# Gated cross-attention and expert FFN layer: setup of the expert, W_i, W_o and W_f weights moved among steps and engines

## The diff under test

The loads of the expert's matrices and of W_i are issued ahead of V's weights and of the first statistics input. W_i and W_f get a buffer each. The lora means, the centring and the split of the lora matrices are done ahead of the steps; two pieces of the fold stand ahead of the values product of step 1, two behind its second scores. GpSimd makes the step weights (`lora_step`). The high and low parts of W_i and W_f are made in two halves each, the scale of W_o and W_f is part of the same instructions, and W_f moves from step 3 to step 2. The statistics of the first layernorm are taken one step later for every group.

```diff
@@ sync: order of the first loads
             sp.dma_start(w_raw["k"], ...).then_inc(setup_k, 16)
+            sp.dma_start(XL[:, 0, :, :], xt_v[0]).then_inc(xt_loaded[0], 16)
             sp.dma_start(w_raw["q"], ...).then_inc(setup_q, 16)
...
+            sp.dma_start(wi_raw[:, :, :], ...).then_inc(setup_wi, 16)
+            sp.dma_start(w_raw["v"], ...).then_inc(setup_v, 16)
+            sp.dma_start(XS[:, 0, :, :], x_v[0]).then_inc(x_loaded[0], 16)
+            sp.wait_ge(bias_row_ready, 1)
...
+            load_mask(0, 0)
+            sp.dma_start(XS[:, 1, :, :], x_v[1]).then_inc(x_loaded[1], 16)
...
+            load_mask(1, 1)
+            sp.dma_start(wf_raw[:, :, :], ...).then_inc(setup_wf, 16)
@@ gpsimd
+            def expert_step_weights():
+                pool.wait_ge(setup_lora, 16 * 11)
+                pool.wait_ge(setup_gates, 96)
+                nc.gpsimd.tensor_scalar(ls_flip, ls_raw, flip[:, 0:1], None, ALU.mult).then_inc(step_split, 1)
+                pool.wait_ge(step_split, 1)
+                nc.gpsimd.tensor_copy(lora_step[:, :], ls_flip).then_inc(step_split, 1)
+                pool.wait_ge(step_split, 2)
+                for n, rows in enumerate((slice(32, 64), slice(96, 128))):
+                    nc.gpsimd.tensor_tensor(lora_step[rows, :], ls_flip[rows, :], lora_step[rows, :].bitcast(F32),
+                                            ALU.subtract).then_inc(step_split, 1)
+                    pool.wait_ge(step_split, 3 + n)
...
                 if near[0]:
                     query_input_low(near[0])
+                if isinstance(i, int) and first == 0:
+                    expert_step_weights()
...
+                if near[0]:
+                    first_deviation(near[0])
                 if near[1]:
-                    first_deviation(near[1])
                     context_low(near[1])
@@ scalar
+            def hidden_weights_high(f):
+                act.wait_ge(w0_ready, 2 * f + 2)
+                act.activation(wi[0][:, :, 512 * f:512 * f + 512], wi_raw[:, :, 512 * f:512 * f + 512], ACT.Copy
+                               ).then_inc(wi_hi, 1)
+            def output_weights_high():
+                act.wait_ge(setup_o, 16)
+                act.activation(w_attn["o"][0][:, :, :], w_raw["o"], ACT.Copy, scale=tanh_g[:, 0:1]).then_inc(o_split, 1)
+            def ffn_weights_high(h):
+                act.wait_ge(setup_wf, 16)
+                act.wait_ge(gate_math, 5)
+                act.activation(wf[0][:, 4 * h:4 * h + 4, :], wf_raw[:, 4 * h:4 * h + 4, :], ACT.Copy,
+                               scale=ffn_gate[:, 0:1]).then_inc(wf_hi, 1)
...
+  step 1: hidden_weights_high(0) after exps(0, 0); output_weights_high() after exps(0, 1);
+          hidden_weights_high(1) after queries_high
+  step 2: ffn_weights_high(0) after exps(0, 0); ffn_weights_high(1) after exps(0, 2)
@@ vector
             split_low(w_attn["q"], w_raw["q"], q_split)
+            centre_lora_row()
+            centre_lora()
+            split_lora()
             for early in range(-2, LOOP_FROM):
                 if early == 1:
+                    dve.wait_ge(step_split, 4)
+                    first_expert(0)
                     dve.wait_ge(v_split, 1)
...
+  step 1: hidden_weights_low(0) after row_maxima(0, 3); first_expert(1) after row_maxima(1, 0);
+          output_weights_low() after row_maxima(1, 3); hidden_weights_low(1) after queries_low
+  step 2: ffn_weights_low(0) after row_maxima(0, 3); ffn_weights_low(1) after row_maxima(1, 3)
...
-                if near[2]:
-                    first_statistics(near[2])
+                if near[1]:
+                    first_statistics(near[1])
@@ tensor
             def first_expert_start():
                 pe.wait_ge(setup_wi, 16)
                 pe.wait_ge(la_centre, 3)
+                pe.wait_ge(la_ready, 1)
+                first_expert(o_bank, 0, 0)
+                first_expert(i_bank[1], 1, 0)
+                pe.wait_ge(w0_ready, 2)
+
+            def first_expert_rest():
+                pe.wait_ge(q_lo, 1)
+                first_expert(y_bank, 0, 1)
                 pe.wait_ge(k_lo, 2)
...
+            lora_means()
             for early in range(-2, LOOP_FROM):
...
                 if early == 1:
+                    first_expert_start()
                     pe.wait_ge(v_split, 2)
```

More of the change, by code:

```diff
@@ L127, in flamingo_layer @@
         bias_row = sb("bias_row", [H, 2 * SEQ])
-        ffn_stage = sb("ffn_stage", [P, FCH * D])
+        wi_raw = sb("wi_raw", [P, DC, DFF])
+        wf_raw = sb("wf_raw", [P, FCH, D])
         XS = sb("XS", [P, 2, GB, D])
@@ L205, in flamingo_layer @@
         lora_split = sem("lora_split")
+        step_split = sem("step_split")
         x_loaded = [sem("x_loaded0"), sem("x_loaded1")]
@@ L267, in flamingo_layer @@
         PARTS = ((1, 0), (0, 1), (0, 0))
-        wi_raw = ffn_stage[:, :].rearrange("p (c f) -> p c f", c=DC)
-        wf_raw = ffn_stage[:, :].rearrange("p (f d) -> p f d", f=FCH)
         w_raw = {n: PT[:, m, :].rearrange("p (c d) -> p c d", c=DC) for m, n in enumerate("qkv")}
         w_raw["o"] = hf[:, 0, :].rearrange("p (c d) -> p c d", c=DC)
+        ls_flip = T[:, 1, 0:2, :, :].rearrange("p a i k -> p (a i k)")
         ls_raw = r1[:, :, :].rearrange("p a b -> p (a b)")
@@ L320, in _, with load_mask @@
                                  ).then_inc(setup_lora, 16)
-            sp.dma_start(wi_raw, wi_t.rearrange("(c p) f -> p c f", p=P)).then_inc(setup_wi, 16)
+            sp.dma_start(wi_raw[:, :, :], wi_t.rearrange("(c p) f -> p c f", p=P)).then_inc(setup_wi, 16)
+            sp.dma_start(w_raw["v"], wv_t.rearrange("(c p) d -> p c d", p=P)).then_inc(setup_v, 16)
+            sp.dma_start(XS[:, 0, :, :], x_v[0]).then_inc(x_loaded[0], 16)
+            sp.wait_ge(bias_row_ready, 1)
+            sp.dma_start(bias_scratch, bias_row[:, :]).then_inc(bias_stored, 16)
+            sp.wait_ge(mask_conv, 1)
+            sp.dma_start(mask_scratch, mask_big[:, :].bitcast(F32)).then_inc(mask_stored, 16)
+            def load_mask(g, par):
+                sp.dma_start(MB[:, par, :, :].rearrange("p b k -> p (b k)").bitcast(F32),
+                             mask_v[bass.ds(g, 1), :].broadcast_to([P, GT])).then_inc(mask_loaded[par], 16)
+            sp.wait_ge(bias_stored, 16)
+            for c in range(DC):
+                for odd in range(2):
+                    src = bass.AP(bias_scratch.tensor, (8 * c + odd) * 2 * SEQ,
+                                  [[1, SEQ], [4 * SEQ, 4], [1, SEQ]])
+                    sp.dma_start(bias[:, :, 2 * c + odd, :], src).then_inc(bias_ready, 16)
+            sp.wait_ge(mask_stored, 16)
+            load_mask(0, 0)
+            sp.dma_start(XS[:, 1, :, :], x_v[1]).then_inc(x_loaded[1], 16)
             sp.dma_start(CT[:, 1, :, :], ctx_v[1]).then_inc(ctx_loaded[1], 16)
@@ L324, in _ @@
             sp.dma_start(w_raw["o"], wo_t.rearrange("(c p) d -> p c d", p=P)).then_inc(setup_o, 16)
+            load_mask(1, 1)
+            sp.dma_start(wf_raw[:, :, :], wf_t.rearrange("(f p) d -> p f d", p=P)).then_inc(setup_wf, 16)
             sp.dma_start(X1[:, 0, :, :], x_v[0]).then_inc(res_loaded[0], 16)
@@ L380, in _ @@
             for early in range(-1, LOOP_FROM):
-                if early == 2:
-                    sp.wait_ge(wi_lo, 1)
-                    sp.dma_start(wf_raw, wf_t.rearrange("(f p) d -> p f d", p=P)).then_inc(setup_wf, 16)
                 step(0, early)
@@ L601, in step @@
                     exps(near[-1], 0, 0)
+                if isinstance(i, int) and first == 1:
+                    hidden_weights_high(0)
+                if isinstance(i, int) and first == 2:
+                    ffn_weights_high(0)
                 if near[-3]:
@@ L611, in step @@
                     exps(near[-1], 0, 1)
+                if isinstance(i, int) and first == 1:
+                    output_weights_high()
                 if near[-3]:
@@ L619, in step @@
                     exps(near[-1], 0, 2)
+                if isinstance(i, int) and first == 2:
+                    ffn_weights_high(1)
                 if near[-3]:
@@ L628, in step @@
                     queries_high(near[0])
+                if isinstance(i, int) and first == 1:
+                    hidden_weights_high(1)
                 if near[-1]:
@@ L645, in _ @@
                     act.activation(w_attn["v"][0][:, :, :], w_raw["v"], ACT.Copy).then_inc(v_split, 1)
[L646 to L653, removed]
                 step(0, early)
@@ L823, in centre_lora_row @@
                                         ).then_inc(la_centre, 1)
-            def scale_output_weights():
-                dve.wait_ge(setup_o, 16)
-                nc.vector.tensor_scalar(w_raw["o"], w_raw["o"], tanh_g[:, 0:1], None, ALU.mult).then_inc(wo_scaled, 1)
             def centre_lora():
@@ L833, in centre_lora @@
                         la_raw[:, c, :, :].rearrange("p e r -> p (e r)"),
```

(78 more changed lines are left out.)

## The computation

```python
def _xattn(src, dst, mask, Wq, Wk, Wv, Wo, rel_bias):
    q, k, v = dst @ Wq.T, src @ Wk.T, src @ Wv.T          # split in 16 heads
    scores = einsum('bqhd,bkhd->bhqk', q, k) + bias[None]
    attn = softmax(where(mask, scores, -1e9), axis=-1)
    return einsum('bhqk,bkhd->bqhd', attn, v).reshape(B, T_q, 256) @ Wo.T
def _expert_ffn(h, wi_w, wo_w, A, Bm):
    inter = relu(h @ wi_w.T + (h @ A.T) @ Bm.T)
    return inter @ wo_w.T
def _ffn(h, ...):
    return sum(top_k_values[k] * _expert_ffn(h, wi_w, wo_w, A[idx[k]], B[idx[k]]) for k in range(2))
x = x + tanh(g_xattn[0]) * _xattn(ctx, _layernorm(x), mask, ...)
x = x + tanh(g_ffn[0]) * _ffn(_layernorm(x), ...)
```

## Baseline

| What | Value |
|---|---|
| median of 3 runs | 1103.87 us (1102.01 to 1104.05) |
| profiled execution, its own time | 1106.67 us |
| its span in the trace | 1105.0 us |
| PE / DVE / ACT / POOL busy | 92% / 67% / 51% / 51% |
| chain that ended last: PE / DVE / ACT | 81% / 8% / 5% |
| mean granted TensorE clock | 0.972 |

### Its profile

One profiled execution on the slowest core, in us unless ns is written; L12 is line 12 of the kernel. 1 busy time (PEld: TensorE's weight loads), 2 busy tenths in 40 slices (PEclk: granted clock), 3 DMA queues, 4 the chain that ended last, 5 costly groups with the idle time before them and its releaser, 6 DMA issues.

```text
span 1105.0 us, 27942 instructions
## 1 busy us (share of the span) xinstructions
PE 1014.0 (92%) x10466; PEld 900.4 (81%) x10466; DVE 735.2 (67%) x1445; ACT 563.0 (51%) x1000; POOL 566.1 (51%) x587
## 2 busy tenths in 40 slices
PE   3675899999999999999999999999999999999986
PEld 2354788888888888888888888898888888888876
DVE  2457677667677776667777766676777766766732
ACT  2032455555555655556556555555465555555443
POOL 2223555556565555555654555555555555656422
PEclk9596899999999999999999999999999999999999
DMA  7201111110111111111111111111111111100000
GB/s 206 81 20 53 35 54 54 39 54 27 50 52 43 52 52 38 52 38 38 52 43 52 52 44 46 48 27 52 46 49 52 52 39 54 35 25 12 11 21 18
DMA packets 54671, 51.64 MB, mean 47 GB/s; under 512 B 4962, under 2 KB 54242, under 8 KB 54626
## 3 DMA queue, kind: packets, MB, share of 16 engines
q1 hardware_dynamic: 53762, 51.01, 15.0%
q10 hardware_dynamic: 864, 0.00, 0.0%
HBM read 42.56 MB, written 8.44 MB: 46 GB/s over the span
## 4 chain that ended last, share of the span: by engine, by line
PE 81%; DVE 8%; ACT 5%; issue 3%; DMA 1%; SPq 1%; POOL 0%; DVEq 0%; POOLq 0%; ACTq 0%
PE y L1169 17%; PE i L1145 16%; PE s L1073 9%; PE i L986 4%; PE s L1057 4%; PE i L1157 4%; PE i L996 4%; PE y L986 4%; PE y L996 3%; PE y L1005 3%; PE o L1086 3%; PE y L1121 3%; PE s L1050 3%; PE o L1095 2%; DVE X L760 2%
## 5 line engine op out<-in xcount | busy, mean ns | idle before, releaser
L440 POOL TENSOR_TENSOR T<-T,top 128x512 f32<-128x512 f32 x256 | 266.2, 1050 | 190.8 <-DVE top L706 190.8
L447 POOL TENSOR_TENSOR H_lo<-hf,H_hi 128x512 fp32r<-128x512 f32 x128 | 165.2, 1290 | 141.3 <-ACT H_hi L585 141.2
L697 DVE SCALAR_TENSOR_TENSOR T<-s,rstd,bias 128x512 f32<-128x512 f32 x256 | 187.1, 742 | 10.5 <-PE s L1057 8.6
L706 DVE TENSOR_REDUCE top<-T 128x4 f32<-128x512 f32 x256 | 171.1, 680 | 3.1
L531 ACT ACTIVATE PT<-s 128x512 f32<-128x512 f32 x256 | 149.5, 598 | 42.5 <-PE s L1073 42.4
L1073 PE MATMUL s<-ident,T 128*128 128x128 f32 x1024 | 153.7, 279 | 4.4 <-POOL T L440 4.4
L777 DVE SCALAR_TENSOR_TENSOR hf<-r,val,i 128x512 f32<-128x512 f32 x128 | 95.4, 745 | 88.5 <-ACT i L576 88.5
L1169 PE MATMUL y<-wf_hi,H_lo 128*128 128x256 f32 x512 | 152.5, 298 | 1.6 <-POOL H_lo L447 1.5
L1145 PE MATMUL i<-XT_lo,wi_hi 128*128 128x256 f32 x512 | 146.1, 285 | 0.3
L1145 PE MATMUL i<-XT_hi,wi_hi 128*128 128x256 f32 x512 | 143.4, 280 | 0.0
L1145 PE MATMUL i<-XT_hi,wi_lo 128*128 128x256 f32 x512 | 143.4, 280 | 0.0
(11 more groups left out here) (143 smaller groups left out, 2367.5 us busy)
## 6 DMA issues: line engine op xcount, KB each, us to landing
CT<-ctx_t SPq DMA_DIRECT2D x32, 256.0 KB, 2.8
XL<-x_t SPq DMA_DIRECT2D x32, 256.0 KB, 2.7
XS<-x SPq DMA_DIRECT2D x32, 256.0 KB, 3.0
X<-x SPq DMA_DIRECT2D x32, 256.0 KB, 3.4
out<-X SPq DMA_DIRECT2D x32, 256.0 KB, 2.2
MB<-mask_scratch SPq DMA_DIRECT2D x32, 128.0 KB, 3.0
bias<-bias_scratch SPq DMA_DIRECT2D x4, 256.0 KB, 4.1
ffn_stage<-wi_t SPq DMA_DIRECT2D x1, 1024.0 KB, 5.0
```

The costliest lines, as they stand in the source:

```text
L440: nc.gpsimd.tensor_tensor(T[:, b, j, :, :], T[:, b, j, :, :], top[:, b, j, :].unsqueeze(2).broadcast_to([P, 4, SEQ]), ALU.subtract).then_i ...
L447: nc.gpsimd.tensor_tensor(HS[1][:, 2 * n:2 * n + 2, :], hf[:, n % 2, :].rearrange("p (f t) -> p f t", f=2), HS[0][:, 2 * n:2 * n + 2, :].b ...
L697: nc.vector.scalar_tensor_tensor(out=T[:, b, j, :, :].rearrange("p i k -> p (i k)"), in0=s_bank[j][:, :], scalar=rstd1[:, par, b:b + 1], i ...
L706: nc.vector.tensor_reduce(top[:, b, j, :], T[:, b, j, :, :], AX_X, ALU.max).then_inc(top_done, 1)
```

## Measured

Change in run time: -2.5%.

The kernel after took 1076.32 us in the median (1074.21 to 1078.35, 4 runs), the kernel before 1103.96 us (1102.01 to 1104.87, 4 runs). The ratio is 0.9752, 95% interval 0.9729 to 0.9775: faster by 27.6 us. The profiled execution took 1075.99 us, its span is 1074.3 us, 30.7 us less than before; the profiled execution of the kernel before took 1106.67 us, 2.7 us above its median.

A forecast was written before the change was run, and what follows sets the result against it. The loop was taken as bound by TensorE and unchanged, so gains lie only in the first 145 us: 2 + 9 + 7 + 3 = 21 us. Predicted 1083 us, range 1075 to 1093.

The forecast's parts named there:

- Start: Before the first values product: the wait for V's low weights goes, half the fold replaces it; 2 us gained.
- Step 1: Pipeline's second step: lora means, half the fold and centring leave, splits enter, 8 us; ScalarE's W_i split halved, 1 us.
- Step 2: Pipeline's third step: VectorE's 9.1 us of splits go, 2.3 us of W_f splits come; 7 us gained.
- Step 3: Pipeline's fourth step: scaling (1.26 us) and splitting W_f (2.2 us) go; 3 us gained.
- The way to a slower kernel: In each of 32 groups, later statistics hold up normalisation or loads, 0.5 us a group; about 1108 us, chance 0.03.

The follow-up runs named there:

- the filler run: Kernel after with W_f's preparation put back, plus five unread fp32 matmuls on TensorE between values product and scores of the pipeline's fourth step; 1083.56 us (1 run).

## Afterwards

### Why the prediction was right, and where its sizes were not

The main cause: setup work that stood on the path of the pipeline's first three steps (pieces of the fold on TensorE, splits on VectorE, the whole splits of W_i and W_f on ScalarE) left it, while the group loop kept its length (878.2 and 878.5 us). VectorE's copy of V opens each step; between these copies steps 1, 2 and 3 became 11.4, 10.6 and 7.9 us shorter in the traces, 29.9 of the 32.3 us gained up to the fourth copy. Putting parts back alone lengthened the steps they belong to: W_f's preparation made step 3 7.3 us longer, the low-rank splits made step 2 6.5 us longer, W_i's fold and split made steps 1 and 2 together 9.5 us longer. The four kernels with one part put back had medians of 1080.5 to 1082.2 us; against the spread of the kernel before in those runs (1103 to 1112 us) such totals alone would prove nothing. The prediction said 1083 us (1075 to 1093) by this mechanism and measured was 1076.32, close to the range's lower end: 21 us forecast, 27.6 gained. Three sizes were too small.

1. **Start: 2 us forecast, 2.4 measured, by other terms, so the agreement is luck.** The forecast held that the wait for the third group's statistics input goes and that half of the fold takes its place on TensorE. The first is right: the later statistics alone, on the kernel before, brought the first copy of V 10.1 us forward, and on the kernel after their removal put it 8.4 us back. The second is not: the two pieces ran from 20.0 to 25.9 us at full clock while TensorE would have waited. With the whole fold back in step 1 the start was only 1.2 us shorter, the length of VectorE's two additions. What took the gain back are things that end close together ahead of the second group's statistics. Its input is now issued at 21.57 us, behind the bias, where the kernel before issued it at 7.75 us, and arrives at 27.5 us. GpSimd, which now makes the step weights, finishes the first group's deviation, which these statistics also wait for, only at 26.9 us. And the fold pieces end at 25.9 us. With W_f alone put back, where the code of the start is the same, the statistics waited for GpSimd and not for the load:

```profile
27.32 0.75 DVE L699 BATCH_NORM_STATS2 stats<-XS 128x6 f32<-128x256 f32 x2 [4.42 <-POOL rstd L411]
```

   So an earlier load alone would gain less than 1 us, an estimate from these ends.

2. **Step 1: 8 us, plus 1 us for ScalarE's split of W_i, forecast; 11.4 measured.** The forecast let some 9 us go with the lora means, half of the fold and the centring, and took off 1 us net for splits that moved in. In the traces 1.1 us are gained up to the end of the second scores, where the centring (1.26 us) stood. From there to the key product 9.4 us are gained: the lora means (1.0 us) and two fold pieces left TensorE. The four pieces took 15.9 us before, the two that stay take 7.9 us: 8.0 us, of which 5.6 are two pieces at full clock and 2.4 a smaller penalty of the half clock. The splits that moved in cost hardly anything there, as the high and low parts of W_i's first half and the high part of W_o are made while TensorE runs the fold. The last 0.9 us are a term that the forecast did not have: the key product ran at a granted clock of 0.50 before and 1.00 now, which is worth 1.25 us, and part of it went again in short waits. Before, then after:

```profile
65.93 2.86 PE i L986 x12
```

```profile
53.00 1.61 PE i L1009 x12
```

   ScalarE's whole split of W_i (1.94 us) did not lengthen this step, as V's copy came right behind the values product. It held up the exponentials behind the copy, so its worth stands in step 2.

3. **Step 2: 7 us forecast, 10.6 measured.** That VectorE's splits count in full was right: the low-rank ones alone were worth 6.5 us. Three terms were off. Both halves of W_f were charged (2.3 us); only the first is on the chain (1.69 us), the second ends under waits. Before, the first scores' results came 1.6 us later behind the copy of V than now, because the exponentials had stood behind ScalarE's splits of W_i and W_o. And the scaling of W_f (1.26 us) was booked in step 3, though it stands ahead of the copy of V. With these terms the 7 us become 10.5.

4. **Step 3: 3 us forecast, 7.9 measured; the largest miss.** The sum held only VectorE's 1.26 and 2.2 us. It put at nothing that ScalarE first waited 3.50 us for VectorE's scaling and then spent 1.91 us on the whole high part of W_f, both ahead of two exponentials that the scores wait for. The chain of waits hid it: it showed a stretch of issue there and no name; and the window read for TensorE's idle time in step 2, 76.5 to 112 us, reached 3.4 us into step 3 and so counted this wait there. The timelines of the kernel before show it:

```profile
108.69 1.91 ACT L653 ACTIVATE wf_hi<-ffn_stage 128x2048 fp32r<-128x2048 f32 x1 [3.50 <-DVE ffn_stage L874]
...
111.72 0.80 PE L1050 MATMUL s<-MB,ones_row 1*128 1x512 f32 x4 [4.87 <-ACT PT L531]
```

   And it left out that TensorE, idle for 4.87 us in that wait, came back at the lower of its two clocks, 1.2 instead of 2.4 GHz (granted 0.50): the scores took 1.28 us and the product with W_o 2.87, in the kernel after 0.72 and 1.62. In the two traces the scores start 3.8 us sooner relative to the copy of V, these two groups are 1.8 us shorter, and W_f's low part (2.2 us) is gone: 7.8 us. With W_f's preparation put back the same wait of 4.87 us returned, and with five idle-time matmuls in it besides, the step was 1.5 us shorter than without them. The Trainium skill, TensorE: Matmul & The Clock Gate, section "What's actually happening", says that the array is throttled by default and that activity releases it; the trace agrees, with 0.48 us for a group of score matmuls after the idle stretch and 0.32 us after the filler. By that rule an idle stretch costs more than its length, which is what the filler run measured.

5. **The way to a slower kernel did not come.** It was that later statistics might hold up the normalisation or the loads of each group by 0.5 us. Pairs of steps take 62.8 us in both kernels, and the kernel before with later statistics alone has the same.

6. **What stays open.** The spans of the traces differ by 30.7 us and the medians by 27.6, because the profiled execution of the kernel before was 2.7 us above its median and that of the kernel after 0.3 below; the lengths of the steps are those of single executions. From the last copy of V to the end, the same code took 79.0 us before, 80.3 after, and 77.4 with the statistics put back, where the granted clock of that stretch was 1.00 and not 0.95 as in the kernel after. Two kernels with the same code up to step 3 took 48.1 and 51.6 us for steps 1 and 2, at clocks of 0.89 and 0.78. Why an execution gets the one or the other clock was not settled; the costs of single parts are therefore sure to about 2 us only, and how much of the fold's cost in step 1 is clock is not separated by a run: with the whole fold put back behind the second scores its four pieces took 13.3 us, in the kernel before 15.9. The lora means, the centring, the split of W_o and the order of the loads were not put back alone; their worth is read from the traces.

### What to carry to other kernels

Setup work that a pipeline's first steps contain costs its full length on the engine that bounds those steps, and a high and low split is a chain over two engines: count the part on each, also where the chain of waits shows only issue. After a long wait of TensorE, price the matmuls behind it at the lower clock. When a wait is removed, look for what the same engine waits for next: here later statistics brought the start 10.1 us forward alone, and 2.4 us with their input issued 14 us later and GpSimd and the fold pieces ending less than 2 us ahead of it.

### What the runs showed of the hardware that was not expected

- Four small VectorE casts (128x64 each, la_hi) took 2.11 us together in the kernel after, while GpSimd computed, and 0.50 us with the statistics put back, where GpSimd was idle until 19.74 us. The timeline of VectorE shows it, first of the kernel after, then of the other:

```profile
16.03 2.11 DVE L874 CAST la_hi<-la_raw 128x64 fp32r<-128x64 f32 x4
```

```profile
15.55 0.50 DVE L873 CAST la_hi<-la_raw 128x64 fp32r<-128x64 f32 x4
```

  The subtractions behind them took 0.63 us in both, in the kernel after still beside GpSimd's work. The Trainium skill, SBUF — State Buffer, section "SBUF: two separate sides", says that VectorE and GpSimd share a pair of ports under an exclusive lock which some forms of VectorE's instructions take. That casts run slower beside GpSimd agrees with it by these two numbers. That the loser waits for the other's whole instruction does not show here: the casts ended at 18.14 us, inside a GpSimd instruction from 16.92 to 19.83 us. No run tests the lock as the cause. The slower casts cost nothing here, as VectorE later waited 5.38 us for a load.

- The same TensorE code ran at different granted clocks from one execution to the next: in step 2 it was 0.92 with W_f put back and 0.78 with the filler besides, and in the end stretch it lay between 0.93 and 1.00 over all kernels.
